# Two graph attention layers: fp16 splits by rows, low parts turned by DMA, values and elu sums on GpSimd

## The chip, the cores and the metric

The kernel runs on all 8 cores of one Trainium2 chip. Each core takes one of the 8 batch entries and does the same work; nothing is exchanged between cores. The metric is the device time in microseconds (us) of the slowest core. Before the change it is 416.32 us, the median of three runs (415.99 to 416.69).

## The reference, cut to what matters

```python
# layer 0: dense attention, one head, C = 256, N = 2048 nodes
h1, h2, h3 = inp @ W1, inp @ W2, inp @ W3
e = leaky_relu(h1 @ h2.T, 0.2)
e = where(adj > 0, e, -1e12)
x = layernorm(inp + relu(softmax(e) @ h3))
# layer 1: 4 heads of D = 64, logits are a sum s_j + d_i
q = (x @ W).reshape(N, 4, 64)
e = leaky(e_src[j] + e_dst[i], 0.2); e = where(adj > 0, e, -9e15)
x = layernorm(x + elu(softmax_j(e) @ q))
```

All numbers are float32; the kernel keeps that accuracy by splitting an operand into a high fp16 part and a low one (the rest), and by multiplying three of the four pairs.

## The kernel before

One program has two stages, `build_dense` (layer 0) and `build_heads` (layer 1). Each writes the orders of its five engines out by hand, and semaphores tie them together; an engine never runs ahead of its own order. N = 2048 nodes are 16 tiles of 128 rows (NT), four banks of 512 columns (NB), and C = 256.

**Prologue.** x transposed, W1, W2, W3 and W are loaded; `make_h3` makes the values h3 (high and low part), `make_a` folds W1 and W2 into one matrix, `make_y` makes the rows that meet x transposed. `extend_w` and `scale_w` prepare the second layer's weights with a norm over all partitions, for which GpSimd runs `partition_all_reduce` (L288) and a power (L291).

**Dense loop, one iteration per tile t of 16 (L455 on, tensor program).** TensorE makes the logits of tile t+1 bank by bank (`make_e`, 6 matmuls of 512 columns a bank, L353), and in between turns the exponentials of tile t (`turn_p`, four float32 transposes a bank, L388) and sums them with h3 (`make_pv`, 12 matmuls a bank, L403 to L405). Every second tile it makes y for two later tiles, and each iteration has the turned x1 and q of the tile before (L415, L425). VectorE adds the edge bias and takes the row maximum (`mask`, L676), applies leaky relu in two halves (L702), subtracts the high fp16 part of the turned exponentials from the float32 in PSUM to get the low one (`low_pT`, L709), builds the bias (L655), and does the layer norm. ScalarE takes the exponential of a whole row of 2048 (L523), copies the high part (`high_pT`, L531), turns the second copy of the edges to masks (`linked`, L511), and from tile 10 on makes the first masks of the second layer (`near_steps`, L1166). `probs` has two slots of 2048 float32, one for tile t and one for t+1. SyncE issues all loads: 0.5 MB halves of adj and of adj transposed in turn, all of x in one 2 MB transfer, and at t = 11 the first logits of layer 1, through memory to all partitions (`spread_s`), for which ScalarE's first near step waits.

**Handover.** After the last tile: layer norm, q of tile 15, the maximum of d, the factors (L1217, L1218), the values of head 0 (`weigh` L1298, high part, `low_part` L1304, in three groups FIRST of 3, 6 and 7 tiles).

**Heads loop.** A step n = 16 h + j (64 in all) makes for head h and source tile j a step mask on ScalarE (L1166: 1 where s + d is positive) and cuts it on VectorE by the edges in two instructions over 512 words (`cut`, L1267 and L1269; both read two tensors in SBUF); RING = 20 slots hold them. TensorE multiplies a mask tile as weights with 65 columns of values, 4 times per mask tile (L1085): first the eight target tiles of half 0 for all 16 j, then those of half 1. Head 0 is masked in two halves (near and far). For each head VectorE weighs the values (L1298, 128x2080), ScalarE copies their fp16 high part (L1196), VectorE subtracts for the low part (L1304). Each half's sums (a piece, 8 tiles) are taken at step TAKEN_AT: `scale_low`, `combine` (L1321, L1329), `invert`, `mix` (L1343) on VectorE, exponential on ScalarE (`grow`), and two sums into x (`add_grown` L1352, `add_positive` L1359) on VectorE. The last half is worked by GROUPS of 2, 2, 2, 1, 1 tiles so that norm and stores start early; GpSimd only makes the powers for the deviations.

Of the kernel before, what the change touches and what calls it, by code (L numbers as in the profile page):

```python
# [19 lines left out]
P = 128  # L20
# [21 lines left out]
PT_RING = 3  # L42
EDGE_BITS = 0x40404040
# [4 lines left out]
NEAR_STEPS = {10: (0, 1), 11: (2, 3), 12: (4, 5, 6), 13: (7, 8), 14: (9,), 15: (10, 11, 12), 16: (13, 14)}  # L48
NEAR_CUTS = {14: (0, 1), 15: (2, 3, 4, 5)}
# [7 lines left out]
def build_dense(nc, sems, st, s_first, edge_rows, xT, x, adj, adj_turned, w1T, w2T, W3, W, a):  # L57
# [16 lines left out]
    with ExitStack() as ctx:  # L74
# [16 lines left out]
        pT_lo = sb("pT_lo", [P, PT_RING, BANK], F16)  # L91
# [26 lines left out]
        y_lo = sb("y_lo", [P, 2, KC, YN], F16)  # L118

# [10 lines left out]
        pT_ps = ps("pT_ps", [P, 2, BANK])  # L130
        out_ps = ps("out_ps", [P, BANK])
# [7 lines left out]
        x_loaded = sem("x_loaded")  # L139
# [31 lines left out]
        pT_lo_full = sem("pT_lo_full")  # L171
# [42 lines left out]
        def sync_program(sp):  # L214
# [17 lines left out]
            def load_turned_edges(j, half):  # L232
                n = 2 * j + half
                if n > 1:
                    sp.wait_ge(linked_full, n - 1)
                sp.dma_start(adjT_in[:, half], adj_turned[j * P:(j + 1) * P, half * EDGE_HALF:(half + 1) * EDGE_HALF]
                             ).then_inc(adjT_loaded[half], 16)

            def spread_s(part):

                first, last = S_PARTS[part]
                into = st.s_near[:] if part == 0 else probs[:, (NT - 2) % 2, first * P:last * P]
                sp.wait_ge(s_part_full, part + 1)
                sp.dma_start(s_first[first:last, :], st.s_rows[0:last - first, :]).then_inc(s_part_stored, 16)
                sp.wait_ge(s_part_stored, 16 * (part + 1))
                if part == 1:
                    sp.wait_ge(pT_turned, NB * (NT - 1))
# [3 lines left out]
            for t in range(1, NT):  # L251
                for half in range(2):
                    load_edges(t, half)
                for half in range(2):
                    load_turned_edges(t - 1, half)
                if t == 1:
                    sp.dma_start(x_all[:], x.rearrange("(t p) c -> p t c", p=P)).then_inc(x_loaded, 16)
                if t == S_PART_AT[0] + 2:
                    spread_s(0)
            load_turned_edges(NT - 1, 0)  # L260
            spread_s(1)
            load_turned_edges(NT - 1, 1)
# [46 lines left out]
        def tensor_program(pe):  # L309
# [68 lines left out]
            def turn_p(t, c):  # L378
                n = NB * t + c
                if c == 0:  # L380
                    pe.wait_ge(probs_full, t + 1)
                if n == 0:
                    pe.wait_ge(ident_ready, 1)
                if n >= 2:
                    pe.wait_ge(pT_lo_full, n - 1)
# [5 lines left out]
            def make_pv(t, c):  # L391
                n = NB * t + c
                pe.wait_ge(pT_lo_full, n + 1)
# [5 lines left out]
                for m in range(TB):  # L399
                    j = TB * c + m  # L400
                    w_hi = pT_hi[:, n % PT_RING, m * P:(m + 1) * P]
                    w_lo = pT_lo[:, n % PT_RING, m * P:(m + 1) * P]
                    nc.tensor.matmul(out_ps[:, 0:C + 1], w_hi, h3_hi[:, j, :], start=(j == 0), stop=False)  # L403
                    nc.tensor.matmul(out_ps[:, 0:C], w_hi, h3_lo[:, j, :], start=False, stop=False)  # L404
                    ins = nc.tensor.matmul(out_ps[:, 0:C + 1], w_lo, h3_hi[:, j, :], start=False, stop=(j == NT - 1))  # L405
# [54 lines left out]
            for t in range(NT):  # L460
                more = t + 1 < NT
                if more:
# [3 lines left out]
                    make_e(t + 1, 1)  # L466
                turn_p(t, 0)
# [5 lines left out]
                if t in S_PART_AT:  # L473
                    turn_s_part(S_PART_AT.index(t))
                make_pv(t, 0)
# [3 lines left out]
                make_pv(t, 1)  # L479
                if not more:  # L480
                    turn_x1(t - 1)
                    turn_edgeless()
                turn_p(t, 3)
                if makes_y(t) is not None:
                    make_y(makes_y(t))
                make_pv(t, 2)
                if t > 0:
                    make_q(t - 1)
                make_pv(t, 3)
# [5 lines left out]
        def scalar_program(act):  # L495
# [24 lines left out]
            def exponentials(t):  # L520
# [1065 lines left out]
```

## Time and profile before

| | us |
|---|---|
| median of three runs | 416.32 |
| the profiled execution | 417.22 |
| its span on the slowest core (core 2) | 415.4 |
| spans of the cores | 408.6 to 415.4 |
| granted clock, dies 0 and 1 | 0.989, 0.995 |
| PE, DVE, ACT, POOL busy | 390.7, 341.8, 276.7, 31.8 |

The span is what the slowest core shows from its first to its last instruction; the profiled execution's time holds about 1.8 us more around it. In a row of the profile, L388 is line 388 of the kernel; PE is TensorE's matmuls, PEld its weight loads, DVE VectorE, ACT ScalarE, POOL GpSimd. Matmul durations are latencies of a pipeline and overlap, so their pitch is read from the starts of the next ones.

### The profile page before, as it was taken

The page shows a single profiled execution, that of the slowest core. Times are in us where ns is not written, and L with a number is a line of the kernel's source. Part 1 is how long each engine was busy: PE and PEld are TensorE (multiplying, and loading weights), DVE is VectorE, ACT ScalarE, POOL GpSimd, SP SyncE. Part 2 cuts the span into 40 slices and gives each one's busy share as a digit, 9 for nine tenths or more (in the row PEclk, how much of TensorE's full clock was granted, in tenths as well). Part 3 has the DMA queues.
Part 4 walks back from the last instruction along what each step waited for, and adds up shares of the span by engine and source line. Part 5 has one row for each costly group of instructions (what it writes and reads, how often), then busy time and mean ns, then how long its engine had stood idle before and what let it go on. Part 6 is the DMA issues. An engine that isn't in the chain of part 4 may idle for free.

```text
span 415.4 us, 14055 instructions; the slowest of 8 cores (408.6 to 415.4 us)
## 1 busy us (share of the span) xinstructions
PE 390.7 (94%) x6189; PEld 328.3 (79%) x6189; DVE 341.8 (82%) x835; ACT 276.7 (67%) x318; POOL 31.8 (8%) x49
## 2 busy tenths in 40 slices
PE   8899989999999999979999989899897999999991
PEld 8756667678667776756787679899897999999991
DVE  2499698778887887758888878999988999978985
ACT  2525454655465646547776668799999999999153
POOL 0300000100110011001001111000000000000021
PEclk9999999999999999999999999899999999999997
DMA  7779556345643563474536312302002000000024
GB/s 193 219 171 301 130 159 204 72 147 189 200 126 90 194 204 82 173 200 105 164 140 204 105 35 75 106 5 105 5 3 89 18 5 3 6 3 5 3 68 141
DMA packets 16968, 46.17 MB, mean 111 GB/s; under 512 B 1597, under 2 KB 6922, under 8 KB 16522
## 3 DMA queue, kind: packets, MB, share of 16 engines
q1 hardware_dynamic: 16906, 45.27, 36.4%
q8 instruction: 48, 0.79, 0.8%
q14 instruction: 14, 0.11, 0.1%
HBM read 43.12 MB, written 2.14 MB: 109 GB/s over the span
## 4 chain that ended last, share of the span: by engine, by line
PE 40%; ACT 28%; DVE 14%; issue 9%; DMA 6%; POOL 1%; SPq 1%; POOLq 0%; DVEq 0%; ACTq 0%
ACT masks L1166 23%; PE e_ps L353 14%; PE out_ps L403 6%; PE out_ps L405 5%; PE out_ps L404 5%; PE pT_ps L388 5%; DMA probs<-xT 3%; PE x_ps L425 2%; DMA s_near<-s_first 2%; PE y_ps L336 2%; DVE probs L676 1%; ACT v L1196 1%; DVE pT_lo L709 1%; ACT grown L1202 1%; DVE masks L1267 1%
## 5 line engine op out<-in xcount | busy, mean ns | idle before, releaser
L1085 PE MATMUL acc<-v,masks 128*128 128x65 f16 x4096 | 136.4, 194 | 4.8 <-DVE masks L1269 3.4
L1085 PEld LDWEIGHTS acc<-v,masks 128*128 128x128 fp8e4 x4096 | 135.4, 98 | 5.8 <-DVE masks L1269 4.1
L1166 ACT ACTIVATE masks<-probs,d_huge 128x2048 fp8e4<-128x2048 f32 (+1 forms) x64 | 108.5, 1773 | 0.0
L531 ACT ACTIVATE pT_hi<-pT_ps 128x512 f16<-128x512 f32 x64 | 38.2, 597 | 69.9 <-PE pT_ps L388 69.7
L403 PE MATMUL out_ps<-h_hi,pT_hi 128*128 128x257 f16 x256 | 70.6, 276 | 5.0 <-DVE pT_lo L709 5.0
L405 PE MATMUL out_ps<-h_hi,pT_lo 128*128 128x257 f16 x256 | 69.9, 273 | 0.0
L404 PE MATMUL out_ps<-h_lo,pT_hi 128*128 128x256 f16 x256 | 69.5, 271 | 0.0
L676 DVE CUSTOM_DVE_ANT_0 probs<-e_ps,edge_bias 128x512 f32<-128x512 f32 x64 | 43.6, 683 | 12.7 <-PE e_ps L353 12.7
L709 DVE TENSOR_TENSOR pT_lo<-pT_ps,pT_hi 128x512 f16<-128x512 f32 x64 | 43.8, 685 | 9.9 <-ACT pT_hi L531 9.9
L1267 DVE SCALAR_TENSOR_TENSOR masks<-masks,adjT 128x512 int32<-128x512 int32 (+1 forms) x80 | 46.2, 578 | 6.9 <-ACT masks L1166 6.9
L353 PE MATMUL e_ps<-xT_hi,y_hi 128*128 128x512 f16 x128 | 48.5, 379 | 0.8 <-DVE bankmax L676 0.8
L353 PE MATMUL e_ps<-xT_lo,y_hi 128*128 128x512 f16 x128 | 48.5, 379 | 0.0
L353 PE MATMUL e_ps<-xT_hi,y_lo 128*128 128x512 f16 x128 | 48.5, 379 | 0.0
L1269 DVE TENSOR_TENSOR masks<-masks,adjT 128x512 int32<-128x512 int32 (+1 forms) x80 | 46.3, 579 | 0.0
L702 DVE SCALAR_TENSOR_TENSOR probs<-probs 128x1024 f32<-128x1024 f32 x32 | 38.9, 1216 | 0.0
L388 PE MATMUL pT_ps<-ident,probs 128*128 128x128 f32 x256 | 38.4, 273 | 0.4 <-ACT probs L523 0.4
L388 PEld LDWEIGHTS pT_ps<-ident,probs 128*128 128x128 f32 x256 | 30.8, 141 | 7.2 <-ACT probs L523 1.2
L523 ACT ACTIVATE probs<-probs,shift 128x2048 f32<-128x2048 f32 x16 | 32.0, 2002 | 6.2 <-DVE probs L702 6.1
L403 PEld LDWEIGHTS out_ps<-h_hi,pT_hi 128*128 128x128 f16 x256 | 24.8, 97 | 11.7 <-DVE pT_lo L709 6.8
L511 ACT ACTIVATE adjT<-adjT_in 128x1024 fp8e4<-128x1024 int32 x32 | 33.5, 1046 | 0.0
L404 PEld LDWEIGHTS out_ps<-h_lo,pT_hi 128*128 128x128 f16 x256 | 25.3, 99 | 4.2
L405 PEld LDWEIGHTS out_ps<-h_hi,pT_lo 128*128 128x128 f16 x256 | 24.7, 97 | 3.6
(146 smaller groups left out, 499.3 us busy)
## 6 DMA issues: line engine op xcount, KB each, us to landing
adj_in<-adj SPq DMA_DIRECT2D x32, 512.0 KB, 7.9
adjT_in<-adj_turned SPq DMA_DIRECT2D x32, 512.0 KB, 6.0
probs<-s_rows SPq DMA_DIRECT2D x3, 1024.0 KB, 5.3
probs<-xT SPq DMA_DIRECT2D x4, 512.0 KB, 11.1
x_all<-x SPq DMA_DIRECT2D x1, 2048.0 KB, 21.1
out<-x_all SPq DMA_DIRECT2D x16, 128.0 KB, 1.9
q<-w SPq DMA_DIRECT2D x2, 256.0 KB, 8.6
s_near<-s_first SPq DMA_DIRECT2D x1, 512.0 KB, 7.2
```

Of the source, the lines that this page charges most:

```text
L353: ins = nc.tensor.matmul(e_ps[:, n % E_RING, :], y[:, slot, k, row:row + P], xt[:, bank, k, :], start=(i == 0), stop=(i == 3 * KC - 1))
L388: ins = nc.tensor.transpose(pT_ps[:, c % 2, m * P:(m + 1) * P], probs[:, t % 2, j * P:(j + 1) * P], ident[:])
L403: nc.tensor.matmul(out_ps[:, 0:C + 1], w_hi, h3_hi[:, j, :], start=(j == 0), stop=False)
L404: nc.tensor.matmul(out_ps[:, 0:C], w_hi, h3_lo[:, j, :], start=False, stop=False)
L405: ins = nc.tensor.matmul(out_ps[:, 0:C + 1], w_lo, h3_hi[:, j, :], start=False, stop=(j == NT - 1))
L676: nc.vector.tensor_tensor_reduce(out=probs[:, t % 2, cols], in0=e_ps[:, n % E_RING, :], in1=edge_bias[:, cols], scale=1.0, scalar=-3e38, o ...
L702: nc.vector.scalar_tensor_tensor(out=probs[:, t % 2, cols], in0=probs[:, t % 2, cols], scalar=ALPHA, in1=probs[:, t % 2, cols], op0=ALU.mu ...
L709: nc.vector.tensor_tensor(pT_lo[:, n % PT_RING, :], pT_ps[:, c % 2, :], pT_hi[:, n % PT_RING, :], ALU.subtract).then_inc(pT_lo_full, 1)
L1085: ins = nc.tensor.matmul(into, weights, v[:, h % 2, j, m, l], start=(first and unit == m == l == 0), stop=True, skip_group_check=True)
L1166: nc.scalar.activation(masks[:, slot(NT * h + j), 0, cols], s_row, ACT.Relu, bias=d_huge[:, h, j:j + 1], scale=HUGE, saturate=False).then_ ...
L1267: nc.vector.scalar_tensor_tensor(out=mask_words[:, slot(NT * h + j), 1, words], in0=at, scalar=EDGE_BITS, in1=edges, op0=ALU.bitwise_xor, ...
L1269: nc.vector.tensor_tensor(at, at, edges, ALU.bitwise_and).then_inc(full, 1)
```

## The change

In the dense stage:
- The exponentials are split before they are turned, row by row. VectorE copies a half row to fp16 (`split_high`) and subtracts it from the float32 (`split_low`), both between tensors in SBUF. TensorE turns only the high part, as fp16; the low part is turned by DMA (`dma_start_transpose`, two of 128x1024 a tile, on SyncE's queue). `low_pT` goes.
- `make_pv` becomes `make_pv_high` (8 matmuls a bank) and, at the end of the iteration, `make_pv_low` (8 matmuls a half, waits for the DMA).
- Leaky relu goes from VectorE to ScalarE (Prelu in two halves), and the exponential is taken in two halves. `probs` now has one float32 slot; the other holds the fp16 parts.
- The two large steps of `scale_w` go to ScalarE, and `scale_w` moves ahead in VectorE's order. x is loaded in quarters, SyncE's order is rewritten, and the first logits are stored and spread at t = 9 instead of t = 11.

In the heads stage:
- Values of heads 1 to 3 are weighed and their low parts made by GpSimd; the high parts are made by a DMA from GpSimd's queue that casts to fp16. For this, rows of the values are 66 numbers apart, of which 65 are used. Head 0's second and third group are weighed by GpSimd too.
- The elu sums of pieces 0 to 5 are made by GpSimd, in four instructions a piece instead of VectorE's two.
- Six of the 48 whole steps (OWN_STEPS) are made by VectorE instead of ScalarE.
- TensorE starts head 0 with the high parts of three tiles (`sum_first`). GROUPS become 3, 3 and 2 tiles; the last two tiles are normalised by VectorE.

```diff
+        p_f32 = probs[:, 0]
+        p_hi = probs[:, 1].bitcast(F16)[:, 0:N]
+        p_lo = probs[:, 1].bitcast(F16)[:, N:2 * N]
+            def turn_low(t, half):
+                n = 2 * t + half
+                sp.wait_ge(p_lo_full, n + 1)
+                if n >= LOW_RING:
+                    sp.wait_ge(pv_made, n - LOW_RING + 1)
+                sp.dma_start_transpose(pT_lo[:, n % LOW_RING], p_lo[:, half * N // 2:(half + 1) * N // 2]
+                                       ).then_inc(pT_lo_full[half], 16)
...
-                    ins = nc.tensor.transpose(pT_ps[:, c % 2, m * P:(m + 1) * P], probs[:, t % 2, j * P:(j + 1) * P], ident[:])
+                    ins = nc.tensor.transpose(pT16_ps[:, c % 2, m * P:(m + 1) * P], p_hi[:, j * P:(j + 1) * P], ident16[:])
...
+            def make_pv_low(t, half):
+                pe.wait_ge(pT_lo_full[half], 16 * (t + 1))
+                for m in range(NT // 2):
+                    j = half * NT // 2 + m
+                    ins = nc.tensor.matmul(out_ps[:, 0:C + 1], pT_lo[:, (2 * t + half) % LOW_RING, m, :], h3_hi[:, j, :],
+                                           start=False, stop=(j == NT - 1))
...
+            def leaky(t, half):
+                cols = slice(half * N // 2, (half + 1) * N // 2)
+                act.wait_ge(masked_full, NB * t + (half + 1) * NB // 2)
+                nc.scalar.activation(p_f32[:, cols], p_f32[:, cols], ACT.Prelu, alpha=ALPHA).then_inc(leaky_full, 1)
...
+                nc.vector.tensor_copy(p_hi[:, cols], p_f32[:, cols]).then_inc(p_hi_full, 1)
...
+                nc.vector.tensor_tensor(p_lo[:, cols], p_f32[:, cols], p_hi[:, cols], ALU.subtract).then_inc(p_lo_full, 1)
...
+        OWN_STEPS = (21, 26, 36, 43, 50, 56)
-        GROUPS = (slice(0, 2), slice(2, 4), slice(4, 6), slice(6, 7), slice(7, 8))
+        GROUPS = (slice(0, 3), slice(3, 6), slice(6, 8))
...
+            def weigh(h, tiles):
+                n = tiles.stop - tiles.start
+                if h > 0 and tiles.start == 0:
+                    pool.wait_ge(v_lo_full, len(FIRST) + h - 1)
+                nc.gpsimd.tensor_tensor(values[:, tiles], q[:, tiles, h, :].unsqueeze(2).to_broadcast([P, n, 2, E]),
...
+            def high_part(h):
+                if h >= 2:
+                    pool.wait_ge(acc_made, 4 * (h - 1))
+                nc.gpsimd.dma_start(v_rows[:, h % 2, 0], value_rows[:]).then_inc(v_hi_landed, 16)
+            def low_part(h):
+                pool.wait_ge(v_hi_landed, 16 * h)
+                nc.gpsimd.tensor_tensor(v[:, h % 2, 1], values[:], v[:, h % 2, 0], ALU.subtract).then_inc(v_lo_full, 1)
+            def add_elu(k):
+                nc.gpsimd.tensor_scalar(grown[:, own], grown[:, own], 1.0, None, ALU.min).then_inc(under_one, 1)
+                nc.gpsimd.tensor_scalar(mixed[:, own], mixed[:, own], 0.0, None, ALU.max).then_inc(positive_full, 1)
+                nc.gpsimd.tensor_tensor(x_all[:, tiles, cols], grown[:, own], x_all[:, tiles, cols], ALU.add
+                nc.gpsimd.tensor_tensor(x_all[:, tiles, cols], mixed[:, own], x_all[:, tiles, cols], ALU.add
...
+            def own_step(n):
+                nc.vector.tensor_scalar(masks[:, slot(n), 0], s_all[:, h % 2], minus_d[:, h, j:j + 1], 2.0,
+                                        ALU.is_ge, ALU.mult, saturate=False).then_inc(own_step_full, 1)
```

## Rows read from the trace of the kernel before

**Rows 1.** The chain of waits, dense loop: start us, duration us, what.
```profile
62.08 2.59 PE e_ps L353 x12
...
159.68 2.59 PE e_ps L353 x12
...
190.13 2.59 PE e_ps L353 x12
...
231.01 1.31 PE e_ps L353 x6
```
**Rows 2.** Stretches: A:B, length, busy us by engine (instructions), PEclk, DMA share, GB/s.
```profile
220.00:240.00 20.00, 20.00 (x146) 14.63 (x145) 17.81 (x48) 13.65 (x20) 1.97 (x3) 1.00 0.48 155
...
320.00:340.00 20.00, 20.00 (x633) 20.00 (x630) 19.93 (x28) 20.00 (x13) 0.00 (x0) 1.00 0.13 50
```
**Rows 3.** The chain again, one bank's four transposes.
```profile
94.10 0.44 PE pT_ps L388 x4
```
**Rows 4.** Timeline of PE (start us, us, engine, line, operation), end of the dense stage.
```profile
254.15 3.40 PE L313 MATMUL pT_ps<-ident 128*128 128x128 bf16 x58
```
**Rows 5.** Timeline of ACT: the first near step of layer 1.
```profile
184.09 1.15 ACT L1166 ACTIVATE masks<-s_near,d_huge 128x1024 fp8e4<-128x1024 f32 x1 [5.71 <-DMA s_near<-s_first]
```
**Rows 6.** Timeline of POOL: the power ahead of the weights' scale.
```profile
48.29 0.59 POOL L291 TENSOR_TENSOR scale<-square_sum,minus_half 128x1 f32<-128x1 f32 x1 [14.05 <-issue]
```
**Rows 7.** Groups by shape, 60 to 245 us: busy us, mean ns, idle before, releaser.
```profile
L702 DVE SCALAR_TENSOR_TENSOR probs<-probs 128x1024 f32<-128x1024 f32 x26 | 31.6, 1216 | 0.0
L655 DVE TENSOR_SCALAR edge_bias<-adj_in 128x1024 bf16<-128x1024 int32 x26 | 16.7, 685 | 0.0
```
**Rows 8.** The same view and stretch, ACT.
```profile
L511 ACT ACTIVATE adjT<-adjT_in 128x1024 fp8e4<-128x1024 int32 x26 | 27.2, 1045 | 0.0
```
**Rows 9.** Issues of DMAs: KB each, median us to landing.
```profile
adj_in<-adj SPq DMA_DIRECT2D x32, 512.0 KB, 7.9
```
**Rows 10.** Timeline of POOL at the start.
```profile
16.77 4.22 POOL L284 TENSOR_TENSOR xT_lo<-probs,xT_hi 128x1024 f16<-128x1024 f32 x2 [15.05 <-ACT xT_hi L498]
```
**Rows 11.** DVE beside it.
```profile
19.05 0.68 DVE L639 TENSOR_TENSOR y_lo<-y_ps,y_hi 128x512 f16<-128x512 f32 x1
19.65 2.50 DVE L655 TENSOR_SCALAR edge_bias<-adj_in 128x1024 bf16<-128x1024 int32 x2
```
**Rows 12.** One line each: min/median/max ns, first and last start, forms.
```profile
L655 DVE TENSOR_SCALAR edge_bias<-adj_in x32: 680/685/1896, 19.6 to 229.6; 128x1024 bf16<-128x1024 int32 x32
...
L302 POOL TENSOR_TENSOR q_sum<-q_sum,q x14: 732/736/1013, 90.7 to 260.6; 128x260 f32<-128x260 f32 x14
```
**Rows 13.** Timelines of POOL and DVE at 253 us.
```profile
253.54 1.01 POOL L302 TENSOR_TENSOR q_sum<-q_sum,q 128x260 f32<-128x260 f32 x1 [4.26 <-ACT q L552]
...
253.54 0.42 DVE L1269 TENSOR_TENSOR masks<-masks,adjT 128x256 int32<-128x256 int32 x1
```
**Rows 14.** Groups by shape, 265 us to the end, DVE.
```profile
L1298 DVE TENSOR_TENSOR values<-q,factor 128x2080 f32<-128x2080 f32 x3 | 7.0, 2319 | 0.0
```
**Rows 15.** Timeline of DVE: cuts of a half step, one piece's sums, a whole cut.
```profile
285.34 0.42 DVE L1269 TENSOR_TENSOR masks<-masks,adjT 128x256 int32<-128x256 int32 x1
285.68 0.56 DVE L1321 TENSOR_TENSOR sums<-acc,s_more 128x390 f32<-128x390 f32 x1
...
287.27 0.42 DVE L1267 SCALAR_TENSOR_TENSOR masks<-masks,adjT 128x256 int32<-128x256 int32 x1
...
289.35 0.68 DVE L1267 SCALAR_TENSOR_TENSOR masks<-masks,adjT 128x512 int32<-128x512 int32 x1
289.95 0.68 DVE L1269 TENSOR_TENSOR masks<-masks,adjT 128x512 int32<-128x512 int32 x1
```
**Rows 16.** Timeline of DVE: the first values of head 0.
```profile
263.57 0.57 DVE L1298 TENSOR_TENSOR values<-q,factor 128x390 f32<-128x390 f32 x1 [0.54 <-ACT factor L1218]
```
**Rows 17.** Timelines: the last cut on DVE, the last matmuls on PE.
```profile
385.39 0.69 DVE L1269 TENSOR_TENSOR masks<-masks,adjT 128x512 int32<-128x512 int32 x1
...
406.86 0.22 PE L1089 MATMUL acc<-mean_v,edgeless_row 128*128 128x65 f16 x2
```

More of the change, by code:

```diff
@@ L42 @@
 PT_RING = 3
+LOW_RING = 3
 EDGE_BITS = 0x40404040
@@ L260, in sync_program, with load_x @@
-            load_turned_edges(NT - 1, 0)
+            def load_x(quarter):
+                tiles = slice(quarter * NT // 4, (quarter + 1) * NT // 4)
+                sp.dma_start(x_all[:, tiles], x[tiles.start * P:tiles.stop * P].rearrange("(t p) c -> p t c", p=P)
+                             ).then_inc(x_loaded[quarter], 16)
+            load_turned_edges(0)
+            load_turned_edges(1)
+            for half in range(2):
+                load_edges(1, half)
+            load_x(0)
+            for half in range(2):
+                load_edges(2, half)
@@ new lines, in sync_program @@
+            for half in range(2):
+                turn_low(0, half)
+            for t in range(NT - 1):
+                if t == S_PART_AT[0]:
+                    store_s(0)
+                load_turned_edges(2 * t + 2)
+                if t == S_PART_AT[0]:
+                    spread_s(0)
+                if t + 3 < NT:
+                    for half in range(2):
+                        load_edges(t + 3, half)
+                turn_low(t + 1, 0)
+                if t < NT - 2:
+                    load_turned_edges(2 * t + 3)
+                turn_low(t + 1, 1)
+                if t < 3:
+                    load_x(t + 1)
@@ L576, in scalar_program @@
                 high_h3(unit)
+            leaky(0, 0)
+            leaky(0, 1)
+            leaky_maximum(0)
             high_h3(6)
-            exponentials(0)
+            exponentials(0, 0)
+            exponentials(0, 1)
             high_h3(7)
-            for t in range(NT):
-                more = t + 1 < NT
-                if more:
-                    if t > 0:
-                        relu(t - 1)
-                    high_pT(t, 0)
-                else:
-                    high_pT(t, 0)
+            for t in range(NT - 1):
+                if t > 0:
@@ L588, in scalar_program @@
                     relu(t - 1)
[L589 to L590 removed]
+                if t == S_PART_AT[0]:
+                    copy_s_part(0)
+                high_pT(t, 0)
+                linked(2 * t)
                 high_pT(t, 1)
[L592 to L596 removed]
+                leaky(t + 1, 0)
@@ L819, in vector_program @@
             low_h3(6)
+            for half in range(2):
+                split_high(0, half)
+                split_low(0, half)
             for t in range(NT - 1):
@@ L1083, in sum_tile @@
                     weights = masks[:, slot(n), m, t * P:(t + 1) * P]
-                    for l in range(2):
-                        ins = nc.tensor.matmul(into, weights, v[:, h % 2, j, m, l], start=(first and unit == m == l == 0),
+                    for l in parts:
+                        ins = nc.tensor.matmul(into, weights, v[:, h % 2, l, j, m], start=(first and unit == m == l == 0),
                                                stop=True, skip_group_check=True)
```

473 lines of the change are left out of this document (265 added, 208 removed).

## The prediction, before the changed kernel was run

> **What bounds the kernel now.** I read the 40 slices first (PE at nine tenths almost throughout), then the chain of waits, then the stretches, then single engines around the places that changed. There are two regimes.
>
> In the dense loop TensorE alone sets the pace. The chain is PE from tile to tile: iteration t = 2 starts at 62.08 and t = 14 at 231.01 [rows 1], 168.9 us for 12 tiles. In a stretch of it PE is busy 20 of 20 us, DVE 17.81, ACT 13.65 [rows 2]. One tile is late: t = 10 runs into ScalarE's first near step, which waited 5.71 us for the spread logits [rows 5]. From t = 11 at 190.13 to t = 14 are three iterations in 40.88, one of them with y (every even t), and from t = 2 to t = 9 at 159.68 seven in 97.6, four with y; so one is 13.2 us, and 14.5 with y. Those of t = 9 and 10, from 159.68 to 190.13, should take 27.7 and took 30.45: a stall of 2.75.
>
> In the heads loop ScalarE and VectorE are full together (20.00 and 19.93 of 20 [rows 2]) and TensorE runs just behind. From the first values (263.57 [rows 16]) to the end of the last cut (385.39 + 0.61 = 386.0) are 122.4 us, to the last matmul 406.9, and 8.5 more to the end of the span [rows 17].
>
> **Dense stage.** Transposes: a bank's four in float32 take 0.44 [rows 3], 0.110 each; matmuls of 128 columns in 16 bits have a pitch of 3.40/58, less their last latency, 0.056 [rows 4]. 16 a tile: 1.76 becomes 0.90, so 0.86 a tile. For the 12 tiles where PE is the path that is 10.3, for the two behind them 1.7. The low products are the same matmuls in another order. Bounds: nothing, if a 16-bit transpose costs what the float32 one does, and 13.7.
>
> What must stay hidden: VectorE drops leaky (2 x 1.22) and four low_pT, and gets two copies (like L655's 1024 elements, 0.69) and two subtractions of 1024 (like L702, 1.22) [rows 7], 3.8 for about 5.2. ScalarE gets leaky, two of 1024 elements (like L511, 1.05 [rows 8]): 2.1 more on 13.65/20 x 13.85 = 9.5, so 11.6 to 12 of a tile of 13.0. That is close, but its order follows PE's, and the half-row exponentials let the first split start early. Only one float32 slot is left: mask of t+2 waits for split_low of t+1, which VectorE has behind it in its own order anyway. I cost this at 0 (bounds -0.5 and +1 a tile: if ScalarE comes late, high_pT of bank 3 is late next and PE waits in make_pv_high).
>
> The DMA transposes are not in the trace. They move 2 x 256 KB a tile, are ready to issue when the tile's exponentials are split and are needed at the end of the iteration after, some 11 us later. The nearest row is a load twice as large, landing in 7.9 us [rows 9]; the DMA engines are busy 0.48 at 155 GB/s in that stretch [rows 2], so 512 KB a tile at the full rate (about 320 GB/s) are 1.6 us of them. On SyncE's queue a transfer behind one that waits is late too: adjT and adj loads stand behind turn_low, and they have an iteration to spare. I take 0; from below it can't gain, from above see the third rival.
>
> The stall at t = 10: logits are stored and spread an iteration earlier, -2.7 (0 to -2.75). Tiles 14 and 15, where VectorE makes PE wait about 1.9 (231.01 to 254.15 is 23.1 [rows 1, 4], the work 21.2): -1.0 (0 to -1.9). Prologue: the power is there at 48.9 [rows 6] whatever the rest does; scale_w now stands ahead of the shift of tile 1 on VectorE, so exponentials, split and turn_p of tile 1 queue behind it: from 48.9, scale 0.3, biases and shift 1.3, exponentials 2.0, low_y and split 1.3, turn at about 53.8, some 2.8 later than now; less the shorter rest, +1.4 (-1 to +3). Handover: s_late two thirds earlier, one near cut (0.67) out of the chain, the six transposes of s_late behind the spread maximum, and sum_first starting on high parts before low ones exist (1.0): -2.5 (-3.5 to 0).
>
> Sum: -10.3 - 1.7 - 2.7 - 1.0 + 1.4 - 2.5 = -16.8.
>
> **Heads stage.** ScalarE loses 3 copies and 6 steps of about 1.9, 17 of its 119 us, and is no longer a bound. VectorE from the first values to the last cut then has: 4 near and 16 far steps of 0.67 and 48 whole of 1.21 (pitches 0.335 and 0.605 [rows 15]), 71.5; own steps, 6 of 2048 elements at two per clock as L655 runs (0.60 for 1024), 6.9 (13.7 at one per clock); sums of six pieces 1.59 each [rows 15], 9.5; invert and mix 0.78, 4.7; first values, their low parts, means, minus_d, 4.8. Total 97.4, where it was 122.4 with its few waits. Gone are 3 x 2 instructions of 2.32 [rows 14] and 12 elu sums of 0.6.
>
> GpSimd now does those, and the two engines disturb each other. L655, a one-input instruction that runs at two elements per clock, began at 19.65 while a subtraction of GpSimd ran until 20.99, and lasted 1.90 in place of 0.69 [rows 10 to 12]: it stood still until GpSimd was done. L639, with one input in PSUM, ran its 0.68 beside GpSimd [rows 11]. The other way round, GpSimd's add that began with a cut lasted 1.01 in place of 0.73 [rows 12, 13]: 0.28 of the cut's pitch of 0.335 kept it out. A cut has two inputs in SBUF, as has nearly all that VectorE does here.
> The Trainium skill, "SBUF — State Buffer", section on SBUF's two separate sides, has it as a rule: VectorE with two SBUF inputs and GpSimd reading SBUF hold the shared pair of ports in turn, each for its whole instruction. The rows agree for the two cases they hold; a cut held up by GpSimd is in no row.
>
> GpSimd's price: 260 elements 0.73, 1024 elements 2.13 (4.22 for two [rows 10, 12]), so 0.26 + 1.83 ns an element. Groups of head 0: 1.7 + 1.9; three weighings and three low parts of 2080: 6 x 4.06 = 24.4; an elu piece is two sums of 512 (1.19 each) and two one-input instructions (between 0.5 and 1.19, I take 0.8): 4.0, five of them ahead of the last cut, 20. Total 48. Without their fixed parts (28 x 0.26) they hold the ports 40.7 us; about 7 of these fall on VectorE's own PSUM instructions and gaps (17 us free of the ports, and GpSimd at work a third of the time). So VectorE is blocked for 34 us: 97.4 + 34 = 131.4 in place of 122.4, +9.0. Bounds: 0 blocked and 48 blocked.
>
> After the last cut: one j of half 0 and the last half, 560 matmuls at 633 per 20 us [rows 2], 17.7 in place of 20.9: -3.2, since PE now waits for VectorE. Tail: groups of 3, 3, 2 tiles in place of five, half of the early moments moved, but two tiles in the last chain and not one: -1.8 (-2.5 to +1). Heads: +9.0 - 3.2 - 1.8 = +4.0.
>
> Sum against the profiled execution: 417.2 - 16.8 + 4.0 = 404.4. That execution stands 0.9 above the median, so the forecast is **403.5 us**, with its own range 396 to 411.
>
> **Rivals.**
> 1. *GpSimd does not hold up cuts* (they share the port more finely than L655 did, or their gaps suffice). Then TensorE sets the pace: 4224 matmuls at 31.65 per us are 133.5 where 265.8 to 407.1 was 141.3; with 1.5 for the wait on group 2 of the first values, heads are -6.3 - 1.8 = -8.1, and the time is 417.2 - 0.9 - 16.8 - 8.1 = 391.4. For it: the only full block seen is of a fast one-input instruction. Against: the add that a cut kept out [rows 13].
> 2. *The whole of GpSimd's time comes on top of VectorE's* (slower side). If the three-dimensional patterns of 65 numbers cost GpSimd 2.3 ns an element and each of its instructions also waits for a cut, it holds the ports 60 us, none of it free: 97.4 + 60 = 157, +35; less 5.0 and 16.8, +13, 429; at the 48 worked out above, nothing free, it is +1.2, 417.5. The point from which it decides is 47 us blocked. I give 420 as its time.
> 3. *The DMA transposes bound the dense stage.* The engines have 13.0 - 6.6 = 6.4 us a tile free for what costs 1.6 at full rate. From four times slower than a plain copy on, each tile becomes longer than PE's; at six times it is 16.2, 3.2 over the 13.0 that I forecast, on 14 tiles: 403.5 + 45 = 448. For it: 2-byte elements; against: only the row of a plain load.
> The Trainium skill, "VectorE: DVE Perf Modes", section on the three transpose paths, times a DMA transpose of one 128x128 block at 1309 ns; 16 blocks a tile one after another would be 21 us, and the dense stage would take 7 us a tile more. By "Advanced Engine Details and Errata", X-Bar Transpose, they run like plain copies. No row here shows either.
>
> **Chances.** Forecast 0.50, rival 1 0.23, rival 2 0.16, rival 3 0.08, nothing measurable 0.03. A difference of 0.2% is what a measurement of this kernel can tell. The forecast's chance and rival 1's are all faster, those of rivals 2 and 3 slower. Faster 0.73, same 0.03, slower 0.24. The range 390 to 421 leaves out rival 3 and the edge of rival 2.
>
> **What would show it.** Right: iterations of the dense loop 0.86 us shorter, a bank's transposes at 0.22; no wait of PE for pT_lo; no 5.7 wait of the near step. In the heads loop cuts of over 0.69 us (up to 4 us) wherever GpSimd works, VectorE or its blocked time full, ScalarE with gaps, PE waiting for L1269. Wrong: cuts at 0.68 beside a busy GpSimd and PE full (rival 1); PE waiting at make_pv_low with a high DMA share (rival 3); ScalarE full in tiles 10 to 14 with PE waiting for pT_hi.

## The result, and the profile after

The changed kernel takes 421.25 us (median of 4 runs, 420.44 to 423.24) where the kernel before took 416.15 beside it (415.98 to 416.69): a ratio of 1.0127, 95% interval 1.0091 to 1.0164. It is 1.3% slower. The forecast was 403.5 us, faster than before, with a range of its own of 396 to 411 and one of 390 to 421 with its rivals. The times of all runs are medians of all executions; the ratios leave out the executions in which a die fell into a slower state with a lower granted clock.

Of the page of the changed kernel (profiled execution 421.21 us, span 419.4 on core 2, the cores 415.3 to 419.4), the busy time by engine, and rows of the busy tenths in 40 slices:

```profile
PE 375.8 (90%) x6189; PEld 310.9 (74%) x6189; DVE 350.6 (84%) x757; ACT 291.1 (69%) x372; POOL 112.0 (27%) x83
...
PE   8898789999999999999999887899627999999692
...
DVE  2498587886878868889898959998996999999885
ACT  2537586676866768778888778949694596487343
POOL 0300000110101101011102124597193435452512
PEclk9999999999999999999999999999965999999998
DMA  8977399695888959978767433220210020000014
```

The slices divide the execution at the handover, slice 25 of 40. To the left the DMA row stands mostly at 7 to 9 tenths, the low parts' transposes among it, and PE stays at nine tenths. To the right POOL has 1 to 9 tenths where it had next to none, and PE has a hole at six and two tenths, with PEclk at six and five in and behind it. Of the 80 us more on POOL than before (31.8) 76 are here.

The dense loop: the chain of waits of the changed kernel (start us, duration us, what), the iterations t = 2, 9, 11 and 13; in [rows 1] t = 2, 9 and 11 started at 62.08, 159.68 and 190.13.

```profile
62.90 2.59 PE e_ps L392 x12
...
155.21 2.59 PE e_ps L392 x12
...
181.42 2.59 PE e_ps L392 x12
...
207.77 2.59 PE e_ps L392 x12
```

The dense stage then ends 11.8 us earlier (242.35, where [rows 4] had 254.15), and the first values start at 251.38 where [rows 16] had 263.57: 12.2 earlier on the slowest core, 11.0 on the mean of the eight (249.0 and 260.0). From there to the end of the last cut it takes 142.5 us (142.0 on the mean of the cores) in place of 122.4. From the end of the last cut at 393.9 to the end of the last matmul at 411.65 it is 17.75 us, and from there to the end 7.75. In the kernel before the last matmul starts at 406.86 and ends at 407.08 [rows 17] (the prediction counted from its start), which gives 21.1 and 8.3 us. So: -12.2 + 20.1 - 3.3 - 0.6 = +4.0 for the span. Everything turns on the stretch of the heads.

DVE in that stretch, groups by shape from 251.4 to 393.9 us (busy us, mean ns, idle before); the same cuts took 0.685 and 0.419 a piece in the kernel before ([rows 15] shows two of each).

```profile
L1411 DVE SCALAR_TENSOR_TENSOR masks<-masks,adjT 128x512 int32<-128x512 int32 x48 | 47.0, 979 | 2.8 <-ACT masks L1265 2.5
L1413 DVE TENSOR_TENSOR masks<-masks,adjT 128x512 int32<-128x512 int32 x48 | 43.9, 915 | 0.0
L1413 DVE TENSOR_TENSOR masks<-masks,adjT 128x256 int32<-128x256 int32 x20 | 11.8, 588 | 0.0
L1411 DVE SCALAR_TENSOR_TENSOR masks<-masks,adjT 128x256 int32<-128x256 int32 x20 | 10.6, 528 | 0.0
...
L1586 DVE SCALAR_TENSOR_TENSOR mean_v<-q_sum,mean_v 128x260 f16<-128x260 f32 x1 | 3.8, 3847 | 0.0
...
L1460 DVE TENSOR_TENSOR v<-q,factor 128x390 f16<-128x390 f32 x1 | 1.9, 1916 | 0.9 <-ACT factor L1308 0.9
```

The four groups of cuts are 113.3 us; at their old durations they would be 96 x 0.685 + 40 x 0.418 = 82.5. The difference, 30.8 us, is time in which a cut counts as busy but, as the timeline below shows, stands still. The low part of the mean (3.85 for 0.43), the first two values (1.92 and 2.10 for 0.57) and the own steps (1.38 on the mean, 1.27 alone) add 7: some 38 us.

Where they stand still, in the timeline of the changed kernel (start us, us, engine, line, operation), rows of DVE and POOL alone:

```profile
306.30 1.42 POOL L1376 TENSOR_TENSOR x_all<-grown,x_all 128x512 f32<-128x512 f32 x1
306.51 1.75 DVE L1413 TENSOR_TENSOR masks<-masks,adjT 128x512 int32<-128x512 int32 x1
307.86 1.54 POOL L1380 TENSOR_TENSOR x_all<-mixed,x_all 128x512 f32<-128x512 f32 x1
308.19 1.75 DVE L1411 SCALAR_TENSOR_TENSOR masks<-masks,adjT 128x512 int32<-128x512 int32 x1
309.36 4.59 POOL L1365 TENSOR_TENSOR v<-values,v 128x2080 f16<-128x2080 f32 x1
309.87 4.62 DVE L1413 TENSOR_TENSOR masks<-masks,adjT 128x512 int32<-128x512 int32 x1
314.02 4.06 POOL L1352 TENSOR_TENSOR values<-q,factor 128x2080 f32<-128x2080 f32 x1
314.41 4.22 DVE L1411 SCALAR_TENSOR_TENSOR masks<-masks,adjT 128x512 int32<-128x512 int32 x1
318.55 0.68 DVE L1413 TENSOR_TENSOR masks<-masks,adjT 128x512 int32<-128x512 int32 x1
```

The two engines take turns. The cut of 309.87 ends at 314.49: the low part on POOL that began before it ends at 313.95, and only then does the cut do its 0.6 us. The cut of 318.55, with POOL's row over, takes 0.68. From 309.87 to 318.55 two cuts are made in a time in which fourteen would follow each other at 0.605, and PE runs out of masks to multiply with: in the whole stretch it waits 17.7 us for cuts where it waited 3.4 before.

### The profile page after: what moved, and what is told of

Its sections match the earlier page's. It is cut to its first block, busy times and chain, and to the rows that moved or that the text cites. A ratio compares the mean times of both kernels' runs of the same rounds, so it can differ in the third digit from the quotient of the medians.

```text
span 419.4 us, 14257 instructions; the slowest of 8 cores (415.3 to 419.4 us)
## 1 busy us (share of the span) xinstructions
PE 375.8 (90%) x6189; PEld 310.9 (74%) x6189; DVE 350.6 (84%) x757; ACT 291.1 (69%) x372; POOL 112.0 (27%) x83
## 4 chain that ended last, share of the span: by engine, by line
PE 40%; DVE 35%; issue 11%; ACT 9%; DMA 3%; POOL 1%; SPq 1%; POOLq 0%; DVEq 0%; ACTq 0%
PE e_ps L392 15%; DVE masks L1413 10%; DVE masks L1411 9%; PE out_ps L447 5%; ACT masks L1265 5%; PE out_ps L439 5%; PE out_ps L440 5%; DMA probs<-xT 3%; PE x_ps L468 2%; PE pT_ps L425 2%; DVE masks L1442 2%; PE y_ps L375 2%; DVE sums L1491 2%; DVE sums L1483 1%; DVE mixed L1507 1%
## 5 line engine op out<-in xcount | busy, mean ns | idle before, releaser
L1265 ACT ACTIVATE masks<-probs,d_huge 128x2048 fp8e4<-128x2048 f32 (+1 forms) x58 | 97.0, 1752 | 0.4 <-PE acc L1171 0.4
L1411 DVE SCALAR_TENSOR_TENSOR masks<-masks,adjT 128x512 int32<-128x512 int32 (+1 forms) x80 | 62.6, 782 | 2.8 <-ACT masks L1265 2.5
L1413 DVE TENSOR_TENSOR masks<-masks,adjT 128x512 int32<-128x512 int32 (+1 forms) x80 | 60.7, 759 | 0.0
L593 ACT ACTIVATE pT_hi<-pT_ps 128x512 f16<-128x512 f16 x64 | 37.9, 593 | 8.8 <-PE pT_ps L425 8.7
L780 DVE TENSOR_TENSOR probs<-probs 128x1024 f16<-128x1024 f32 x32 | 39.2, 1225 | 1.1
L585 ACT ACTIVATE probs<-probs,shift 128x1024 f32<-128x1024 f32 x32 | 35.0, 1151 | 2.9 <-DVE shift L765 2.9
L341 POOL TENSOR_TENSOR q_sum<-q_sum,q 128x260 f32<-128x260 f32 x14 | 13.6, 968 | 81.0 <-ACT q L614 81.0
L573 ACT ACTIVATE probs<-probs 128x1024 f32<-128x1024 f32 x32 | 33.6, 1054 | 1.4 <-DVE bankmax L751 1.4
L773 DVE CAST probs<-probs 128x1024 f16<-128x1024 f32 x32 | 28.0, 875 | 4.5 <-ACT probs L585 4.4
L447 PE MATMUL out_ps<-h_hi,pT_lo 128*128 128x257 f16 x256 | 31.6, 274 | 0.0
```

Source lines behind the costliest of these rows:

```text
L447: ins = nc.tensor.matmul(out_ps[:, 0:C + 1], pT_lo[:, (2 * t + half) % LOW_RING, m, :], h3_hi[:, j, :], start=False, stop=(j == NT - 1))
L585: nc.scalar.activation(p_f32[:, cols], p_f32[:, cols], ACT.Exp, bias=shift[:, t % 2:t % 2 + 1]).then_inc(probs_full, 1)
L593: nc.scalar.activation(pT_hi[:, n % PT_RING, :], pT16_ps[:, c % 2, 0:BANK], ACT.Copy).then_inc(pT_hi_full, 1)
L780: nc.vector.tensor_tensor(p_lo[:, cols], p_f32[:, cols], p_hi[:, cols], ALU.subtract).then_inc(p_lo_full, 1)
L1265: nc.scalar.activation(masks[:, slot(NT * h + j), 0, cols], s_row, ACT.Relu, bias=d_huge[:, h, j:j + 1], scale=HUGE, saturate=False).then_ ...
L1411: nc.vector.scalar_tensor_tensor(out=mask_words[:, slot(NT * h + j), 1, words], in0=at, scalar=EDGE_BITS, in1=edges, op0=ALU.bitwise_xor, ...
```

## The experiments

**One side of GpSimd's work at a time.** The theory: GpSimd's instructions hold up VectorE's two-input ones. The rivals: VectorE is late for its own reasons (six own steps, the order of its work), or the DMA of the values is late.

First, the elu sums of pieces 0 to 5 back on VectorE (the wait of `mix` for GpSimd's sums goes with them):

```diff
-            add_elu(0)                      # gpsimd_program, and so on to add_elu(5)
+                    if n == first + 6:      # vector_program
+                        add_grown(k)
+                    if n == first + 7:
+                        add_positive(k)
```

> The changed kernel with only the elu sums of pieces 0 to 5 back on VectorE (two instructions of 128x512 at about 0.69 us each, 8.2 us in all), the values of heads 1 to 3 still made by GpSimd. The theory (GpSimd's instructions that read SBUF hold up VectorE's two-input instructions): of the changed kernel's 142.5 us from the first values to the last cut, 38.6 are VectorE held up; GpSimd's six pieces (37 us of busy time) go, the three weighings and three low parts (some 26 us) stay, so the cuts' 123.3 us of busy time fall by 10 to 20 and 8.2 us of sums are added: 410 to 419 us, likeliest 416. The rival (VectorE is late because of its own six steps and the order of its work, GpSimd doesn't matter): 8.2 us more work on the engine that is behind, 421 to 429 us, and the cuts stay at a mean of 0.9 to 1.0 us.

Measured: 411.86 us, ratio to the kernel before 0.9897 (0.9863 to 0.9931).

Second, the values of heads 1 to 3 back:

```diff
-            weigh(1, slice(0, NT))          # gpsimd_program; likewise heads 2 and 3
-            high_part(1)
-            low_part(1)
+                if n == 7:                  # vector_program; heads 2 and 3 at 31, 34 and 39, 44
+                    weigh(1, slice(0, NT), values[:], values_full)
+                if n == NT + 1:
+                    low_part(1, slice(0, NT), (whole_hi_full, 1))
+                if n == NT:                 # scalar_program; at 33 and 42
+                    high_part(1)
```

> The changed kernel with the values of heads 1 to 3 back on VectorE (six instructions of 128x2080 at 2.32 us, 13.9 us) and their high parts back on ScalarE, in memory rows of 66 numbers as in the change; the elu sums of pieces 0 to 5 and the first head's two weighings stay on GpSimd. The theory (GpSimd holds VectorE up): the 26 us of weighings and low parts, each of which covered three or four cuts, go, the 37 us of elu pieces stay; less is held up than is added: 408 to 419 us, likeliest 414. The rival (own steps, order): 14 us more on VectorE, 425 to 435 us. A second rival (the values' DMA and its landing of 5.2 us made TensorE late): TensorE's waits for v go and its waits for masks stay, about 419.

Measured: 413.15 us, 0.9941 (0.9919 to 0.9963).

Third, both, and the first head's weighings of groups 1 and 2 too:

```diff
-            weigh(0, FIRST[1])              # gpsimd_program
-            weigh(0, FIRST[2])
+            weigh(0, FIRST[1], values[:, FIRST[1]], weighed_full)    # vector_program
+            weigh(0, FIRST[2], values[:, FIRST[2]], weighed_full)
```

> Both of them, and the first head's two weighings too: GpSimd does nothing in the heads but the last roots. VectorE then has the 113.7 us that it was busy in the kernel before between first values and last cut, and six own steps of 1.1 to 1.3 us. The theory (GpSimd holds VectorE up): cuts at 0.685 us again, first values to last cut 122 to 126 us where the changed kernel has 142.5; 399 to 405 us, likeliest 401.5, so faster than the kernel before by about 3.5%. The rival (own steps and order): 421 us or more. If the dense stage's change were worth nothing: 416 or more.

Measured: 404.17 us, 0.9727 (0.9677 to 0.9777). From the first values to the last cut it takes 124.7 us. DVE from 250 to 400 us:

```profile
L1408 DVE TENSOR_TENSOR masks<-masks,adjT 128x512 int32<-128x512 int32 x48 | 32.9, 685 | 0.0
L1406 DVE SCALAR_TENSOR_TENSOR masks<-masks,adjT 128x512 int32<-128x512 int32 x48 | 32.9, 685 | 4.2 <-ACT masks L1267 4.0
L1408 DVE TENSOR_TENSOR masks<-masks,adjT 128x256 int32<-128x256 int32 x20 | 8.4, 418 | 0.0
L1406 DVE SCALAR_TENSOR_TENSOR masks<-masks,adjT 128x256 int32<-128x256 int32 x20 | 8.3, 417 | 0.3 <-ACT masks L1267 0.3
L1437 DVE TENSOR_SCALAR masks<-probs,d_less 128x2048 fp8e4<-128x2048 f32 x6 | 7.6, 1268 | 0.0
```

Taking 8 us of sums onto the engine that is behind made the kernel 9.4 us faster; taking 14 us of values onto it, 8.1; both, with the two first weighings, 17.1. The two repairs add up, as independent hold-ups would, and the cuts are back at 0.685 and 0.418. The rival of the own steps and the order of work wanted 421 us and more of all three, and that of the DMA about 419 of the second: both are out. The same four groups of cuts are 95.9 us in the first run and 97.0 in the second, 13.4 and 14.5 above 82.5: the values held up about as much as the elu sums. I had given the elu sums too little (expected 416).

Fourth, without own steps (`OWN_STEPS = ()`, all else as in the third):

> As the run with nothing on GpSimd, and ScalarE makes every step again (no own steps on VectorE): the heads' work as in the kernel before, behind the changed dense stage. By the theory VectorE loses 7 us of work and ScalarE gets 6 steps of 1.05 us, to 119 us of busy time as before: 122 us again, 398 to 403 us, within 2 us of the run with own steps. By the rival (own steps are what costs): some 15 to 20 us faster than the run with own steps.

Measured: 402.0 us, 0.9656 (0.9632 to 0.968). The own steps neither cost nor gave much. VectorE now waits 9.4 us for ScalarE's steps where it waited 4.0.

**The rows of 65.** `ROW = E` in place of `E + 1`, no memset:

> The changed kernel with rows of 65 numbers in memory instead of 66 (and without the memset of the 66th), all else as changed. The theory (the time was lost on VectorE's ports) gives the row length no part in it: 421 us, within 1. If the longer rows themselves slowed TensorE's reading of v or GpSimd's and VectorE's work on it, it is faster: 2080 instead of 2112 numbers, 1.5%, of some 30 us is 0.5 us at most, unless odd rows cost; if rows of 66 help (starts of rows aligned to 4 bytes), it is slower than 422.

Measured: 420.79 us, 1.0118 (1.0079 to 1.0157), beside 421.25 and 1.0127. The length of the rows has no part in the time that can be told.

**Which of GpSimd's instructions hold VectorE up.** Three kernels made from the one with nothing on GpSimd, with instructions on GpSimd (the fillers) whose results nobody uses or waits for. The first has 50 additions with two inputs in SBUF:

```diff
+            nc.gpsimd.memset(room[:], 0.0).then_inc(room_full, 1)
+            pool.wait_ge(far_mask_full, 4)
+            for i in range(50):
+                pool.wait_ge(room_full, i + 1)
+                nc.gpsimd.tensor_tensor(room[:, 0:288], room[:, 0:288], room[:, 0:288], ALU.add).then_inc(room_full, 1)
```

> The kernel with nothing on GpSimd (404.2 us), and 50 additions of a 288-element float32 tile to itself (both inputs in SBUF) on GpSimd, one after the other, from the fourth cut of the first head's far half on. They belong to no result and nobody waits for them. By 0.26 + 1.83 ns an element one is about 0.8 us, 40 in all. The theory (each instruction of GpSimd that reads SBUF holds up a VectorE instruction of two inputs for its whole length): while they run, cuts last about 1.2 us where they last 0.685 alone, and the time is 10 to 30 us longer: 414 to 434. The rival (what cost was the data dependence between the engines, VectorE or ScalarE waiting for GpSimd's results): 404, within 1.

Measured: 420.65 us, 1.011 (1.0075 to 1.0146). Of the 17.1 us that the third kernel had won back, 16.5 are lost again, with no data between the engines. Groups by shape from 250 to 400 us, the filler's on POOL and the cuts' on DVE:

```profile
L1403 POOL TENSOR_TENSOR room<-room 128x288 f32<-128x288 f32 x50 | 47.6, 953 | 15.4 <-DVE masks L1414 11.5
...
L1412 DVE SCALAR_TENSOR_TENSOR masks<-masks,adjT 128x512 int32<-128x512 int32 x48 | 37.2, 775 | 1.8 <-ACT masks L1268 1.6
L1414 DVE TENSOR_TENSOR masks<-masks,adjT 128x512 int32<-128x512 int32 x48 | 37.1, 773 | 0.0
L1414 DVE TENSOR_TENSOR masks<-masks,adjT 128x256 int32<-128x256 int32 x20 | 13.0, 652 | 0.0
L1412 DVE SCALAR_TENSOR_TENSOR masks<-masks,adjT 128x256 int32<-128x256 int32 x20 | 12.7, 636 | 0.0
```

Its timeline, the rows of DVE and POOL from 272 us on:

```profile
272.31 0.88 DVE L1414 TENSOR_TENSOR masks<-masks,adjT 128x256 int32<-128x256 int32 x1
272.99 3.95 POOL L1403 TENSOR_TENSOR room<-room 128x288 f32<-128x288 f32 x5
273.12 0.88 DVE L1412 SCALAR_TENSOR_TENSOR masks<-masks,adjT 128x256 int32<-128x256 int32 x1
273.93 0.88 DVE L1414 TENSOR_TENSOR masks<-masks,adjT 128x256 int32<-128x256 int32 x1
274.73 0.89 DVE L1412 SCALAR_TENSOR_TENSOR masks<-masks,adjT 128x256 int32<-128x256 int32 x1
```

The engines alternate, cut, filler, cut, filler: the cuts' starts are 0.81 apart (273.12, 273.93, 274.73) where [rows 15] has 0.335, and the fillers, five in 3.95 us, 0.79. One filler holds a cut up for 0.47. The cuts' groups are 100.0 us, 17.5 above 82.5: 0.35 for each of the 50.

The second has a hundred memsets of the same 288 elements, `nc.gpsimd.memset(room[:, 0:288], 0.0)`, which write SBUF and read nothing:

> As the run with two-input fillers, but the 100 fillers are memsets of the same 288 elements: GpSimd writes SBUF and reads nothing. The theory (it is reading that holds the ports): cuts stay at 0.685 and the time at 404, within 1.5. A rival (any instruction of GpSimd on SBUF, a write too, holds VectorE up, or each one's start does): cuts longer while they run, 408 us or more.

Measured: 404.08 us, 0.9712 (0.9688 to 0.9736). POOL's memsets, a hundred in 35.7 us, and the cuts beside them in the same two views:

```profile
L1403 POOL MEMSET room<- 128x288 f32 x100 | 35.7, 357 | 17.2 <-DVE masks L1414 11.5
...
L1414 DVE TENSOR_TENSOR masks<-masks,adjT 128x512 int32<-128x512 int32 x48 | 33.0, 687 | 0.0
```

The four groups of cuts are 82.7 us, 0.2 above 82.5, and the time is that of the kernel without fillers (404.17). GpSimd at work on memsets costs nothing that can be told; of the fillers tried only those that read SBUF hold VectorE up.

The third has 50 minima with one input, `nc.gpsimd.tensor_scalar(room[:, 0:288], room[:, 0:288], 1.0, None, ALU.min)`:

> As the run with two-input fillers, but each of the 50 is a minimum with 1.0 (one input in SBUF, 288 elements), like half of the change's elu piece. If one input is enough to hold VectorE up for the whole instruction, the cuts beside them are as long as with two inputs, 10 us or more in all (414 and up); if only instructions of two inputs do, 404 within 1.5.

Measured: 410.13 us, 0.9857 (0.9834 to 0.9881), between the two answers that I had written down.

```profile
L1403 POOL TENSOR_SCALAR room<-room 128x288 f32<-128x288 f32 x50 | 73.6, 1472 | 15.6 <-DVE masks L1414 11.6
...
L1414 DVE TENSOR_TENSOR masks<-masks,adjT 128x512 int32<-128x512 int32 x48 | 36.6, 762 | 0.0
L1412 DVE SCALAR_TENSOR_TENSOR masks<-masks,adjT 128x512 int32<-128x512 int32 x48 | 35.0, 729 | 2.4 <-ACT masks L1268 2.2
```

All four groups of cuts are 89.6 us here, 7.1 above 82.5: 0.14 a filler, against 0.35 with two inputs. No cut of this kernel lasts longer than 0.91 us, so none waited for a whole filler; two rows of its timeline:

```profile
272.14 4.98 POOL L1403 TENSOR_SCALAR room<-room 128x288 f32<-128x288 f32 x4
...
276.25 0.91 DVE L1412 SCALAR_TENSOR_TENSOR masks<-masks,adjT 128x512 int32<-128x512 int32 x1
```

But GpSimd itself needs longer for one: 0.93 at the least (0.66 with two), 1.47 on the mean.

**A better balance?** With nothing on GpSimd, three and four own steps:

```diff
-        OWN_STEPS = (21, 26, 36, 43, 50, 56)
+        OWN_STEPS = (26, 43, 56)            # the other kernel: (20, 26, 52, 57)
```

> Nothing on GpSimd, and three own steps on VectorE (26, 43, 56) instead of six or none. With six VectorE was the fuller engine from the first values to the last cut (118 of 122.9 us, ScalarE 109), with none ScalarE (121, VectorE 112). With three both have about 115 and TensorE 112 to 114: if the fuller of the two sets the pace, the stretch of 123 to 124 us falls to 118 to 121 and the time from 402 to 397 to 400 us. The rival (the stretch is held by the order in which pieces are taken and TensorE's own work, not by the sum of either engine): 401 to 404 as with six or none.

> Nothing on GpSimd, and four own steps (20, 26, 52, 57), in the two stretches in which VectorE waited for ScalarE without them (270 to 310 us, 2.5 us free in each 20, and 350 to 370, 3 us free) and none in between (310 to 330, where VectorE was full). If the place matters more than the number, this is the fastest, 396 to 399 us; if only the sums count, as with three, 397 to 400; if neither, 401 to 404.

> The kernel with nothing on GpSimd and no own steps once more, on the same chip as the runs with three and four: 402 us, within 1; it is what those two are measured against.

Measured: 401.61, 401.72 and 402.01 us; ratios 0.9652 (0.9621 to 0.9683), 0.9656 (0.9627 to 0.9684), 0.9665 (0.9633 to 0.9698). My expectations, 397 to 400 with three and 396 to 400 with four, fell. The stretch from first values to last cut stays at 122.2 with three (250.32 to 372.48) and 123.4 with four, as it is 123.3 with none: neither VectorE's sum nor ScalarE's sets it alone. The stretches of 20 us with three own steps (busy us and instructions of PE, PEld, DVE, ACT, POOL, then PEclk, DMA share, GB/s):

```profile
290.00:310.00 20.00, 17.73 (x558) 17.01 (x555) 19.42 (x33) 19.58 (x12) 0.00 (x0) 1.00 0.16 56
310.00:330.00 20.00, 20.00 (x668) 20.00 (x665) 19.93 (x31) 20.00 (x13) 0.00 (x0) 1.00 0.02 5
330.00:350.00 20.00, 17.28 (x511) 16.92 (x507) 19.65 (x33) 18.42 (x12) 0.00 (x0) 0.91 0.02 4
350.00:370.00 20.00, 20.00 (x668) 20.00 (x665) 18.00 (x32) 17.92 (x11) 0.00 (x0) 1.00 0.02 4
```

The bound moves: TensorE is full in 310 to 330 and 350 to 370, and waits 4.8 us in all for cuts in the stretches of 290 to 310 and 330 to 350, before the pieces taken at 308 and 344. Why none of the three engines is full throughout is open; that the order in which pieces are taken matters is a guess, as no run tried another order. These kernels keep the change's dense stage, handover and groups, and are 3.4% faster than the kernel before, 4.7% faster than the change.

## Why the prediction was wrong

By the terms of its sum, against the two profiled executions:

| term | predicted | measured |
|---|---|---|
| dense stage and handover, to the first values | -16.8 | -12.2 |
| first values to last cut | +9.0 | +20.1 |
| after the last cut | -3.2 | -3.3 |
| tail | -1.8 | -0.6 |
| sum | -12.8 | +4.0 |

**The stretch of the heads, +20.1 for +9.0, is the step that failed, and it turned the sign.** The mechanism was the forecast's own: GpSimd holds up cuts. What was wrong is the size of this term. Of the 11.1 us missing, 4 are time that VectorE was blocked, 6 are idle time of VectorE that the sum put at nothing, and 1 is its own work.
- *VectorE blocked, 34 us.* It was about 38, and that it came so near is partly luck: GpSimd worked far longer than forecast, and held VectorE for a smaller share of it. It was to work 48 us; its rows below are 72, and with head 0's two weighings (3.6) and a memset it is 76 ahead of the last cut. The low parts and weighings of heads 1 to 3 are 29 us for 24.4, since cuts keep GpSimd out as well. The worst term is the elu piece, 4.0 us with one-input instructions at 0.8. POOL by shape in the changed kernel, 251.4 to 393.9 us:

```profile
L1365 POOL TENSOR_TENSOR v<-values,v 128x2080 f16<-128x2080 f32 x3 | 17.3, 5776 | 4.4 <-DMA v<-values 4.4
L1373 POOL TENSOR_SCALAR grown<-grown 128x512 f32<-128x512 f32 x6 | 15.3, 2548 | 50.2 <-ACT grown L1295 50.2
L1352 POOL TENSOR_TENSOR values<-q,factor 128x2080 f32<-128x2080 f32 x3 | 11.8, 3928 | 5.9 <-DVE v L1466 5.7
L1374 POOL TENSOR_SCALAR mixed<-mixed 128x512 f32<-128x512 f32 x6 | 9.8, 1638 | 0.0
L1380 POOL TENSOR_TENSOR x_all<-mixed,x_all 128x512 f32<-128x512 f32 x6 | 9.2, 1535 | 0.9
L1376 POOL TENSOR_TENSOR x_all<-grown,x_all 128x512 f32<-128x512 f32 x6 | 8.8, 1469 | 0.0
```

  A one-input instruction of 512 elements takes 1.64 (second line of TENSOR_SCALAR), not 0.5 to 1.19: the bound "no dearer than two inputs" was wrong. A piece is 7.2 us with its time kept out, and the sixth (385.7 to 393.5) also came ahead of the last cut, where five were counted. A one-input instruction holds VectorE for less of its own time (0.14 of 0.93 in the experiment), and that kept it from being worse.
  The Trainium skill, "GPSIMD Engine Reference", section "Engine selection", calls one-input work on GpSimd "roughly line-rate" and two-input work about 2x slower than on VectorE. For two inputs of 512 elements the trace agrees, 1.43 to 1.54 us against 0.685 for a sum on VectorE; for one input it does not, and the measurement decides: 1.64 us, more than with two.
- *VectorE's idle time, nothing in the sum.* It had 6: 2.5 waiting for ScalarE, and 3.2 waiting for TensorE at 324.8, where all such waits of the kernel before come to 0.7. The prediction had "VectorE or its blocked time full" and gave no term for what blocked cuts do to TensorE. The rows suggest how they come back: held-up cuts starve TensorE, its granted clock falls, and the piece that VectorE wants to take comes late. In the timeline of PE:

```profile
319.29 3.92 PE L1171 MATMUL acc<-v,masks 128*128 128x65 f16 x68 [2.81 <-DVE masks L1413]
...
324.99 2.19 PE L1171 MATMUL acc<-v,masks 128*128 128x65 f16 x67
```

  68 matmuls took 3.92 us after TensorE had waited 4.28 and 2.81 for single cuts (8.77 of 20 us busy in 300 to 320, mean granted clock 0.68), 67 took 2.19 five microseconds on. The step from 58 to 33 ns a matmul goes with the step of the granted clock, 0.50 (1.2 GHz) from 319 to 323 us and 1.00 (2.4 GHz) from 325 to 330. No run changed this by itself.
- *VectorE's own work, 97.4.* 142.5 less 38 and 6 is 98.5: right to 1 us.

The Trainium skill, "SBUF — State Buffer", section "SBUF: two separate sides", says that VectorE with two SBUF inputs locks the pair only against a GpSimd instruction that reads SBUF. The three fillers agree (17.5, 7.1 and 0.2 us of cuts held up for two inputs, one and none). It also has the lock held for the whole instruction; for the 4.59 us of the low part the trace agrees. For the one-input filler it doesn't: cuts of at most 0.91 us for 0.685 and 0.14 a filler on the mean, where the shortest filler is 0.93.

**The dense stage and handover, -12.2 for -16.8.** Most mechanisms hold: a bank's four transposes hold TensorE for 0.22 us where [rows 3] has 0.44, iterations are 12.6 and 13.66 us with y where 12.34 and 13.64 were forecast, the wait of the near step at t = 10 is gone, PE waited for no low transpose. Term by term to the first values, 0.8 - 9.5 - 3.1 - 0.4 = -12.2:
- Prologue: t = 2 starts 0.8 late for +1.4, 0.6 better.
- From t = 2 to t = 11: 9.5 for 10.4 (nine tiles at 0.86 and the stall's 2.7).
- From t = 11 to the end of the stage: 3.1 for 5.3 (five tiles at 0.86, and 1.0 for tiles 14 and 15). In 220 to 240 PE was 18.65 of 20 us busy where [rows 2] has 20.00, and ScalarE 16.47 where it had 13.65; PE waited for pT_hi, for ScalarE's reading of out_ps and for VectorE's normalised x. The step that failed is "tiles 14 and 15, -1.0", with the cover over ScalarE's added work that I had cost at 0: both engines come late there. Which of the two comes first is open.
- Handover: 0.4 for 2.5 to the first values (9.03 us for 9.42), 0.7 to the first matmul on masks (253.35 for 265.82, less the 11.8 of before). Without GpSimd's weighings, in the kernel with no own steps, it is 1.3: there d_top starts 6.3 us behind the last low product where it was 6.1, from it to the first values it takes 2.7 us for 3.3, and from these to the first matmul 1.3 for 2.3. So half of the 2.5 was not there, and half of the rest was lost beside GpSimd: the first values, 0.57 us of work, lasted 1.92, as GpSimd's first weighing began beside them (251.36).

On the mean of the cores the gain is 11.0, so about a microsecond of it depends on the core that is read.

**Rivals.** The first (GpSimd doesn't hold up cuts) is out by the timeline and by the fillers. The second gave 420 us, near what was measured, but by luck: its condition is from 47 us blocked on, and 38 were; the rest came by the idle time, which it does not have. What it had right is that the elements cost GpSimd more and that its instructions wait for cuts. The third is out: the DMA transposes landed after 4.5 us (median of 32, 6.8 at most) beside a DMA share of 0.74 to 0.99 (60 to 200 us), and PE never waited for one. The 21 us a tile that the prediction worked out for blocks one after another are not borne out: a tile's sixteen blocks went in two such transposes. The Trainium skill, "Advanced Engine Details and Errata", section "X-Bar Transpose (TRN2)", has them as fast as regular DMAs. The trace agrees only roughly: the loads beside them landed after 5.1 us, but move 512 KB where a transpose moves 256.

**After the last cut** the forecast 17.7 held to a tenth (17.75). **The tail** gave 0.6 of its 1.8. Perhaps the second tile in VectorE's last chain takes back what the fewer groups give; no run showed it by itself.

## What to carry to other kernels

Work moved from a full VectorE to an idle GpSimd was not free here, where both read SBUF: the elu sums and the values, moved back one at a time, took 17 and 20 us of hold-ups with them (30.8 us of held-up cuts less the 13.4 left in the first experiment, and less the 14.5 left in the second, plus the 3.4 by which the mean's low part had been late), while VectorE needs 8 and 14 us to do them itself. A held-up instruction looks busy in a profile, so compare the mean duration of a group by shape with its shortest before believing that the engine has that much to do.

## What the runs showed of the hardware that was not expected

- A GpSimd minimum with one input of 288 elements takes 0.93 us at the least, an addition with two 0.66; of 512 elements 1.64 against 1.43 to 1.54. Yet the one with one input holds a VectorE cut up for 0.14 us and the one with two for 0.35 to 0.47.
- GpSimd's two-input fillers and VectorE's cuts alternate one by one: 0.81 us from cut to cut in place of 0.335, each with one filler between.
- They do not always alternate: the first low part on GpSimd lasted 8.14 us (270.20 to 278.34) where the other two took 4.6. Twelve cuts went past it 0.335 apart until VectorE turned to sums in PSUM at 274.24, and only the cut after these stood still (2.79 us for 0.42). What decides between the two is open.
- 32 DMA transposes of 128 x 1024 in 16 bits cost SyncE 1.24 us each to issue, and no wait of TensorE. The DMA share from 60 to 200 us is 0.85 where it was 0.52; part of that may be the new order of the loads.
